# A fused attention and expert block: reordered projections, moved blanking, and down-router logits on four TensorE tiles

**Profiler page.** One profiled execution on the slowest core, in us unless ns is written; L12 is line 12 of the kernel. 1 busy time (PEld: TensorE's weight loads), 2 busy tenths in 40 slices (PEclk: granted clock), 3 DMA queues, 4 the chain that ended last, 5 costly groups with the idle time before them and its releaser, 6 DMA issues. The chain is left out here.

```text
span 1243.4 us, 32927 instructions
## 1 busy us (share of the span) xinstructions
PE 1014.7 (82%) x13642; PEld 543.6 (44%) x13650; DVE 762.9 (61%) x1428; ACT 572.1 (46%) x1077; POOL 230.0 (18%) x369
## 2 busy tenths in 40 slices
PE   3888888888888887778999688888888887659998
PEld 1712222222222222268898443333333332459987
DVE  6498877878778781332243777777777770433323
ACT  1104666666666667544231002655555557335211
POOL 5312061542702000100100432112222000100000
PEclk9658999999999999999999776999999999899988
DMA  7100000000000000000000082000000000000000
GB/s 170 35 1 1 1 10 1 10 9 0 9 1 0 0 0 1 1 5 4 3 2 3 20 160 25 2 10 10 10 10 3 9 10 9 11 4 4 2 11 27
DMA packets 77768, 18.74 MB, mean 15 GB/s; under 512 B 67712, under 2 KB 76928, under 8 KB 77248
## 3 DMA queue, kind: packets, MB, share of 16 engines
q1 hardware_dynamic: 76320, 16.39, 7.1%
q10 hardware_dynamic: 1312, 0.43, 0.2%
HBM read 9.48 MB, written 5.24 MB: 12 GB/s over the span
## 5 line engine op out<-in xcount | busy, mean ns | idle before, releaser
L780 ACT ACTIVATE probs<-score 128x512 f32<-128x512 f32 (+3 forms) x896 | 436.4, 553 | 342.9 <-PE score L628 210.7
L810 DVE TENSOR_REDUCE mx<-unit 128x1 f32<-128x1024 f32 x256 | 301.0, 1218 | 35.4 <-PE unit L692 34.8
L692 PE MATMUL unit<-kt,qt_max 56*128 56x512 bf16 (+3 forms) x896 | 247.4, 385 | 68.7 <-DVE mx L806 30.2
L628 PE MATMUL score<-qt,kt 56*128 56x512 bf16 (+3 forms) x896 | 266.2, 362 | 29.3 <-ACT probs L780 23.8
L655 PE MATMUL weighted<-probs,v_aug 128*32 128x512 f32 (+3 forms) x1792 | 223.3, 570 | 11.0 <-ACT ysum L770 7.1
L806 DVE CUSTOM_DVE_ANT_0 masked<-unit,late 128x128 bf16<-128x128 f32 (+7 forms) x256 | 183.1, 754 | 34.2 <-PE unit L692 32.3
L692 PEld LDWEIGHTS unit<-kt,qt_max 56*128 56x128 bf16 x896 | 54.1, 95 | 286.3 <-DVE mx L810 127.8
L628 PEld LDWEIGHTS score<-qt,kt 56*128 56x128 bf16 x896 | 70.5, 93 | 141.9 <-ACT probs L780 107.8
L589 POOL COPY v_aug<-qkv 128x256 f32<-128x256 f32 x14 | 5.6, 401 | 389.7 <-PE weighted L655 389.7
L655 PEld LDWEIGHTS weighted<-probs,v_aug 128*32 128x32 f32 x1792 | 36.5, 108 | 60.4 <-issue 38.2
L1077 PE MATMUL pair<-fa,hid 64*64 64x64 f32 x1024 | 59.9, 282 | 2.8 <-DVE fb L1164 2.8
(11 more groups left out here) (177 smaller groups left out, 1333.6 us busy)
## 6 DMA issues: line engine op xcount, KB each, us to landing
scratch_qkv<-rows SPq DMA_DIRECT2D x8, 384.0 KB, 3.4
qkv<-scratch_qkv SPq DMA_DIRECT2D x32, 96.0 KB, 3.1
x<-in_L_attn_a_x SPq DMA_DIRECT2D x4, 256.0 KB, 6.6
wd<-in_L_ffn_W_down SPq DMA_DIRECT2D x1, 1024.0 KB, 12.3
router_dn<-router_dn SPq DMA_DIRECT2D x1, 1024.0 KB, 6.8
scratch_y<-y SPq DMA_DIRECT2D x8, 128.0 KB, 4.5
yrows<-scratch_y SPq DMA_DIRECT2D x8, 128.0 KB, 2.1
out<-x SPq DMA_DIRECT2D x8, 128.0 KB, 1.9
```

Source lines behind the costliest of these rows:

```text
L628: ins = nc.tensor.matmul(score[u % 3][:, off:BANK], kt[par][rows, g // 2, kb * P:kb * P + P], qt[par][rows, g // 2, qh * BANK + off:(qh + ...
L692: ins = nc.tensor.matmul(ubuf[:, h:end], qt_max[rows, pair, t * P:t * P + P], kt[par_prep][rows, pair, h:end], start=True, stop=True)
L780: nc.scalar.activation(probs[:, u % NP, off:BANK], score[u % 3][:, off:BANK], ACT.Exp, scale=scale).then_inc(probs_ready, 1)
L810: nc.vector.reduce_max(mx[:, pair, t, g:g + 1], ubuf[:, 0:width], AXX).then_inc(unit_done, 1)
```

**Timings so far.**

| what | value |
|---|---|
| median of 3 runs (lowest to highest) | 1244.81 us (1239.94 to 1256.96) |
| the profiled execution's own time | 1245.16 us |
| its span in the trace | 1243.4 us |
| TensorE busy | 1014.7 us (82%) |
| VectorE busy | 762.9 us (61%) |
| ScalarE busy | 572.1 us (46%) |
| GpSimd busy | 230.0 us (18%) |
| mean granted TensorE clock | 0.933 |

**Task.**

```python
x = x + attn_a(layernorm(x))        # 16 heads of 8, inner layernorm with ln_g, ln_b, then Wq, Wk, Wv and biases
x = x + ffn(layernorm(x))
x = x + attn_b(layernorm(x))        # causal, 16 heads of 8, one qkv kernel
x = x + ffn(layernorm(x))           # the same weights again
# ffn: x is seen as tokens of 1024 = 32 x 32 values
def kmoe(x_flat, W_router, A, B, scale, bias):      # 64 experts, top 2
    logits = x_flat @ W_router.T
    vals, idx = top_k(logits, 2)
    probs = softmax(vals)
    Y = einsum('nkoi,nij,nkpj->nkop', A[idx], x_flat.reshape(-1, d1, d2), B[idx])
    return einsum('nkop,nk->nop', Y, probs).reshape(n, -1) * scale + bias
h = gelu(kmoe(tokens, W_up, A_up, B_up, ...))       # 32x32 -> 64x64
y = kmoe(h, W_down, A_down, B_down, ...)            # 64x64 -> 32x32; its logits contract over 4096 values
```

**Patch.**

- First projection, loads: the norm weights are queued first among ScalarE's loads and have a semaphore of their own, as have the biases; the projection weights are queued directly after x, and the router weights only after all of x has landed.
- First projection, TensorE: the router transposes are interleaved with the projection's tiles from the eighth tile on, in place of following them all.
- Blanking: a call now blanks the buffers of one parity. The first projection blanks parity 0 before the normalisation, the second after it; parity 1 is blanked at the start of each attention. The causal masks are made in the first attention and no longer in the first projection.
- Down logits: even steps of the contraction accumulate in partitions 0 to 63, odd ones in partitions 64 to 127, for both token halves, each half in a PSUM bank of its own. The turn multiplies by a matrix of two stacked identities, which sums the two parts.

```diff
 STACK = 64
 ROUTED = 17
 CHUNKS, CH = 4, TILES // 4
-CONSTANTS, BLANKS = 7, 10
+CONSTANTS, BLANKS = 8, 5
 STACK_USED = 56
...
         self.split_link, self.mid_done, self.mid_moved = (self.sem(c, n) for n in ("split_link", "mid_done", "mid_moved"))
-    def load_constants(self, act, const):
+    def load_constants(self, act, ln_in, bias_in, rest_in):
         a = self.a
+        act.dma_start(self.ln_g[:], a["L0_attn_a_ln_g"].rearrange("(p o) -> p o", o=1)).then_inc(ln_in, 16)
+        act.dma_start(self.ln_b[:], a["L0_attn_a_ln_b"].rearrange("(p o) -> p o", o=1)).then_inc(ln_in, 16)
         for n, k in enumerate(("bq", "bk", "bv")):
-            act.dma_start(self.b_qkv[:, n * D:(n + 1) * D], a["L0_attn_a_" + k].partition_broadcast(P)).then_inc(const, 16)
-        act.dma_start(self.ln_g[:], a["L0_attn_a_ln_g"].rearrange("(p o) -> p o", o=1)).then_inc(const, 16)
-        act.dma_start(self.ln_b[:], a["L0_attn_a_ln_b"].rearrange("(p o) -> p o", o=1)).then_inc(const, 16)
-        act.dma_start(self.b_qkv_b[:], a["L0_attn_b_qkv_bias"][0].partition_broadcast(P)).then_inc(const, 16)
-        act.dma_start(self.scale_up[:], a["L0_ffn_scale_up"].partition_broadcast(P)).then_inc(const, 16)
-        act.dma_start(self.scale_dn[:], a["L0_ffn_scale_down"].partition_broadcast(P)).then_inc(const, 16)
+            act.dma_start(self.b_qkv[:, n * D:(n + 1) * D], a["L0_attn_a_" + k].partition_broadcast(P)).then_inc(bias_in, 16)
+        act.dma_start(self.b_qkv_b[:], a["L0_attn_b_qkv_bias"][0].partition_broadcast(P)).then_inc(rest_in, 16)
+        act.dma_start(self.scale_up[:], a["L0_ffn_scale_up"].partition_broadcast(P)).then_inc(rest_in, 16)
+        act.dma_start(self.scale_dn[:], a["L0_ffn_scale_down"].partition_broadcast(P)).then_inc(rest_in, 16)
         for half in range(2):
             act.dma_start(self.bias_up[64 * half:64 * half + 64, :],
-                          a["L0_ffn_bias_up"].rearrange("(o p) -> o p", p=F1)).then_inc(const, 16)
-        return 10 * 16
+                          a["L0_ffn_bias_up"].rearrange("(o p) -> o p", p=F1)).then_inc(rest_in, 16)
+        return 5 * 16
     def make_constants(self, pool, chain):
...
             nc.gpsimd.affine_select(out=m[:], in_=m[:], pattern=[[-1, P]], compare_op=ALU.not_equal,
                                     fill=1.0, base=0, channel_multiplier=1).then_inc(chain, 1)
         nc.gpsimd.memset(self.of_k[:], 0.0).then_inc(chain, 1)
+        pool.wait_ge(chain, 7)
+        nc.gpsimd.tensor_tensor(self.fold[:], self.ident[:, 0:64], self.ident[:, 64:P], ALU.add).then_inc(chain, 1)
         pool.wait_ge(chain, CONSTANTS)
         for g in range(4):
             nc.gpsimd.memset(self.of_k[32 * g:32 * g + 32, g % 2:g % 2 + 1], 1.0).then_inc(self.ks_made, 1)
...
         self.rest = self.sb(c, "rest", [P, 4 * TPB, HD])
         self.qkv_back = [self.sem(c, "qkv_back") for _ in range(QUADS)]
-    def blank_inputs(self, pool, blank, done):
+    def blank_inputs(self, pool, b, blank, done):
         nc = self.nc
-        for b in range(2):
-            nc.gpsimd.memset(self.k_stack[b][:], 0.0).then_inc(blank, 1)
-            nc.gpsimd.memset(self.q_stack[b][:], 0.0).then_inc(blank, 1)
-            nc.gpsimd.memset(self.v_aug[b][:], 0.0).then_inc(blank, 1)
-        pool.wait_ge(blank, done + 6)
-        for b in range(2):
-
-            nc.gpsimd.memset(self.k_stack[b][:, :, :, :, 0:2], 1.0).then_inc(blank, 1)
-            nc.gpsimd.memset(self.v_aug[b][:, :, :, :, HD:HD + 1], 1.0).then_inc(blank, 1)
+        nc.gpsimd.memset(self.k_stack[b][:], 0.0).then_inc(blank, 1)
+        nc.gpsimd.memset(self.q_stack[b][:], 0.0).then_inc(blank, 1)
+        nc.gpsimd.memset(self.v_aug[b][:], 0.0).then_inc(blank, 1)
+        pool.wait_ge(blank, done + 3)
+        nc.gpsimd.memset(self.k_stack[b][:, :, :, :, 0:2], 1.0).then_inc(blank, 1)
+        nc.gpsimd.memset(self.v_aug[b][:, :, :, :, HD:HD + 1], 1.0).then_inc(blank, 1)
     def values_of(self, qkv, i, par):
         return (self.v_aug[par][:, :, :, :, 0:HD].rearrange("p u t h e -> p (u t h) e"), qkv[:, i, :, 2 * HD:3 * HD])
...
             ROUTERS = 1 + F1 // 8 + 1 if first else 0
             BURST, BURST_END = (0, 0) if first else (50, 100)
             FIRST_QUAD = TPB if first else 0
+            STEPS = []
+            for t in range(TILES):
+                STEPS.append(("rows", t))
+                if first and t >= TPB - 1:
+                    STEPS.append(("router", t - TPB + 1))
+            STEPS += [("router", ROUTERS - 1)] * first
+            fills = lambda step: CHUNKS + STEPS.index(step) + 1
             @block.tensor
             def _(pe):
...
                     ins.then_inc(filled, 1)
                 if first:
                     pe.wait_ge(w_in, 3 * 16)
-                for t in range(TILES):
-                    if t % CH == 0:
-                        pe.wait_ge(by_act, t // CH + 1)
-                    if t >= 4:
-                        pe.wait_ge(by_dve, t - 3)
-                    nc.tensor.matmul(bank[4 + t % 4][:, 0:3 * D], xt[:, t, :], w[:], start=True,
-                                     stop=True).then_inc(filled, 1)
-                self.keep_clock(bank[0], BURST_END, self.identb[:])
-                for j in range(ROUTERS):
+                for kind, j in STEPS:
+                    if kind == "rows":
+                        if j % CH == 0:
+                            pe.wait_ge(by_act, j // CH + 1)
+                        if j >= 4:
+                            pe.wait_ge(by_dve, j - 3)
+                        nc.tensor.matmul(bank[4 + j % 4][:, 0:3 * D], xt[:, j, :], w[:], start=True,
+                                         stop=True).then_inc(filled, 1)
+                        continue
                     b = bank[j % 4]
+                    pe.wait_ge(by_act, CHUNKS + j - 3)
                     if j == 0:
                         pe.wait_ge(routers_in, 3 * 16)
                         for r in range(TOKROWS):
                             ins = nc.tensor.transpose(b[:, r * 64:(r + 1) * 64], wu[:, r * D:(r + 1) * D],
                                                       self.ident[0:64, 0:64])
                     elif j < ROUTERS - 1:
-                        if j >= 4:
-                            pe.wait_ge(by_act, CHUNKS + j - 3)
                         wd_by_p = wd[:].rearrange("e (o p) -> e p o", p=F1)
                         for p in range(8):
                             for c in range(2):
...
                                                        wd_by_p[:, 8 * (j - 1) + p, 32 * c:32 * c + 32],
                                                        self.ident[0:64, 0:64], start=True, stop=True)
                     else:
-                        pe.wait_ge(by_act, CHUNKS + j - 3)
                         for g in range(4):
                             ins = nc.tensor.matmul(b[32 * g:32 * g + 32, 0:D1], bd[:], self.ident[0:32, 0:32],
                                                    start=True, stop=True)
                     ins.then_inc(filled, 1)
+                self.keep_clock(bank[0], BURST_END, self.identb[:])
             @block.scalar
             def _(act):
                 if first:
-                    total = self.load_constants(act, const)
+                    rest = self.load_constants(act, ln_in, bias_in, rest_in)
                 for j in range(CHUNKS):
                     act.wait_ge(filled, j + 1)
                     dst = xt[:, CH * j:CH * j + CH, :].rearrange("p t r -> p (t r)")
...
                         nc.scalar.activation(dst, bank[j][:], ACT.Identity).then_inc(by_act, 1)
                     else:
                         if j == 0:
-                            act.wait_ge(const, total)
+                            act.wait_ge(ln_in, 2 * 16)
                         nc.scalar.activation(dst, bank[j][:], ACT.Identity, bias=self.ln_b[:],
                                              scale=self.ln_g[:]).then_inc(by_act, 1)
...
                 dst, src = self.values_of(qkv, 0, 0)
                 nc.scalar.activation(dst, src, ACT.Copy).then_inc(v_built, 1)
                 for j in range(ROUTERS):
-                    act.wait_ge(filled, CHUNKS + TILES + j + 1)
+                    act.wait_ge(filled, fills(("router", j)))
                     b = bank[j % 4]
                     if j == 0:
                         dst, src = self.router_up[:].rearrange("p r e -> p (r e)"), b[:]
...
                     else:
                         dst, src = self.bias_dn[:], b[:, 0:D1]
                     nc.scalar.activation(dst, src, ACT.Copy).then_inc(by_act, 1)
+                if first:
+                    act.wait_ge(rest_in, rest)
             @block.gpsimd
             def _(pool):
                 if first:
                     self.make_constants(pool, self.made)
+                    self.blank_inputs(pool, 0, self.made, blanked - BLANKS)
                 self.layernorm_pool(pool, s, twice=first)
```

(43 more changed lines are left out.)

**Outcome.** New time over old: 0.972, so faster.

The kernel after the change took 1214.01 us as a median of 4 runs (1206.04 to 1228.72), beside 1250.29 us for the kernel before on the same chip (4 runs, 1239.94 to 1256.96). The ratio is 0.972, with a 95% interval of 0.965 to 0.980: faster by about 35 us.

What follows compares the result with a forecast made beforehand. The prediction took TensorE to work to each stage's end, held back by what reaches it last from elsewhere. Gains of 16.5 + 5 + 12 - 0.3 = 33 us gave 1212 us, range 1200 to 1226.

Steps and rivals of the forecast that it cites:

- The blanking beside the normalisation: Both projections: moving GpSimd's memsets away from the last normalisation chunk takes about 8.3 us off the path twice, 16.5 us.
- the wait for the constants: First projection: ScalarE's table load, at 22.16 us after all constants, should stop waiting with the norm weights queued first.
- the 5 us for the interleaved router transposes: First projection: filling TensorE's waits with router transposes, part of them at the higher clock, gains an estimated 5 us.
- the clock of 0.50 behind it: First projection: 15.1 us of router transposes stood behind the matmuls at 1.2 GHz; part would run at the higher clock.
- The delay that the prediction allowed for: First projection: the later router loads hold back some of the estimated 5 us; no separate size given.
- The four tiles: Down logits in each mixture: four 64x64 tiles take 8 us instead of 14, 12 us less; wider copy returns 0.3 us.
- The rival: Down logits: tiles writing the same partitions run one after the other, about 28 us a stage; slower overall given 0.03.
- The 1258 us: Whole kernel: time if logits tiles serialise, 28 us more in all, and late router loads eat the first projection's gain.
- The second blanking: Attention: about 5 us of GpSimd memsets before a stack needed much later; may slow VectorE's first copies.

**Why the prediction was right, and which of its terms was not.**

The time came out as forecast: 1212 us predicted, from 1244.8 us for the kernel before and 33 us of gains; 1214 us measured, beside 1250.3 us. The kernel became faster because three stretches of the path became shorter: the first projection by 10.9 us at an equal granted clock (53.78 us in the second of two profiles of the kernel before, to 42.85 us), the second by 9 to 11 us (38.08 and 39.89 us in the two, to 28.85), and the down logits with their turn by 6.5 us in each mixture (15.01 to 8.52). Together that is 33 to 35 us, beside the 35 us of the ratio. About half of it is a VectorE operation in each projection that no longer waits 8.5 us for GpSimd's memsets, in the first projection only together with the new order of the loads; 13 us are the down logits on four tiles.

**The blanking beside the normalisation: the mechanism was right.** The prediction took 8.3 us off the path in each projection, because the last chunk of four tiles took 9.39 us beside GpSimd's memsets and other chunks 1.1 us. After the change it took 1.12 us. With half of the memsets put back beside it, it took 5.0 us in both projections, and the attentions started 4.6 and 5.2 us later. The wait is one and not many: beside all memsets the first of the chunk's four operations took 8.82 us instead of 0.34, and the second waited with it, while the last two were as quick as ever. In the first projection the first operation began 0.09 us after the first memset and ended at 24.96 us, 0.07 us after the last large memset. Six large memsets ran back to back, and it got no turn between them. Beside half of them it took 4.44 us and again ended within 0.1 us of the last large one. VectorE's statistics, in contrast, take 0.87 us for four tiles with or without memsets beside them, and its copies out of PSUM 0.69 us. The Trainium skill states this in "SBUF — State Buffer", section "Who interferes with whom": an operation such as `tensor_scalar` in a mode that uses both ports and a GpSimd operation exclude each other, the second one fully blocks, and an operation with one SBUF input outside those modes does not contend. The trace agrees: the blocked operation lasts as long as the large memsets do (8.82 us beside 8.8 us of them, 4.44 us beside 4.4 us, 0.34 us beside none), and the statistics did not slow down.

**In the first projection it was not a term of its own.** The prediction counted 8.3 us for the chunk, provided that the wait for the constants went too. The runs showed how hard that condition was: with the blanking moved alone, the first matmul came at 25.82 us instead of 25.94, because ScalarE waited for every constant until 23.6 us; with the new order of the loads alone it came at 24.32 us, because the chunk lasted until 23.9 us; with both it came at 15.78 us. So the 10.2 us are the work of both together. Of them 1.8 us come from x itself, whose last chunk VectorE could take up at 10.42 us instead of 12.22, and about that lead, 1.6 us, is all that the loads alone brought.

**The step that failed is the 5 us for the interleaved router transposes.** The prediction took TensorE's idle time in the projection and the clock of 0.50 behind it as what the interleaving would win. Put back behind the projection, with all else as in after, the transposes made the attention start at 41.67 us instead of 42.85: the interleaving costs 1.2 us. A pair of one tile and one group of transposes takes 2.19 us in the timeline of after (24.16 to 26.35 us), while in a row a tile takes 0.64 us (from one weight load to the next) and a group of transposes 1.22 us (9.80 by 8). That is 0.33 us more for each pair, about 2.6 us for eight, against the 2.03 us wait that it fills. This accounts for 0.6 of the 1.2 us; the rest was not resolved, and both starts are of single executions. The Trainium skill's "TensorEngine Tiling (Array Packing)", section "Tiling Modes", says that a change of the tiling mode drains the engine; the tiles use the whole array and the transposes 64x32 of it, and the extra 0.33 us agrees with that, but no run here separates the drain from other costs of alternating.

**The clock was not a property of that order either.** The transposes behind the projection ran at 0.50, or 1.2 GHz, in two of five profiles with the old start of the projection, and took 13.88 us; in the other three they ran at 1.00, or 2.4 GHz, and took 9.80 us. In the first profile of the kernel before, TensorE had been busy for 4.5 of the first 25.9 us and for 13.2 of the next 15.2 us, in which the clock fell; in the second profile of the same kernel it had been busy for 4.6 and 13.2 us of the same stretches, and the clock did not fall. In the three profiles whose first matmul came at 20 us or before, the clock did not fall in this stage. Whether the earlier start prevents the fall stays open: two of five against none of three does not settle it. The delay that the prediction allowed for, by router weights that are loaded later, did not come: the transposes began at 22.66 us, in turn with the tiles.

**The four tiles were right, and a little better than priced.** The down logits were to run on four 64x64 tiles of TensorE instead of two. Predicted were 8 us instead of 14 for each stage, at 31 ns a record as in the up logits; measured were 7.22 us instead of 14.19, 28 ns a record. The price was high because the 2.0 us of the 64 up-logit records hold the 0.27 us of the last one; without it both run at 27 ns. With this part alone in the old kernel both stages took 8.52 us with their turn, as in after. The change also gives each half of the array's rows a PSUM bank of its own, where before both wrote one bank, and this alone could have halved the time if the two tiles had waited for each other there. They had not: on the whole array a record of 384 columns takes 320 ns in a row (0.64 us a tile of two records), so 107 ns for 128 columns; 55 ns is about half of that and 28 ns about a quarter, as two and four tiles side by side would give.

The rival, that tiles with the same output partitions run one after the other, was priced at 28 us a stage, which is what no overlap at all would take (256 records of 107 ns); 7.22 us rules it out. The 1258 us put on it do not come out of its own terms: 1244.8 us and 28 us, less the 8.3 us of the second projection, are about 1264 us. The Trainium skill's same page, sections "Tiling Modes" and "Restrictions and Gotchas", says that 64x64 tiles work independently and that different row tiles must not use one PSUM bank at once. The trace agrees with the independence. On the bank no run here shows a cost: the kernel before had both halves of the rows in one bank, and ran at 55 ns.

**The second blanking cost nothing.** Moved into the attention, its memsets ran beside VectorE's copies out of PSUM, which took 0.69 us each as before. The first attention with the mixture up to the down logits took 541.9 us with the blanking moved alone and 542.4 and 544.6 us in the two profiles of before, and the second attention 423.0 us beside 420.3 and 431.2 us.

**The total agrees more closely than its terms.** For the first projection the prediction had 13.3 us (8.3 and 5) and the runs showed 10.9; for the second 8.3 and 9 to 11; for the down logits 11.7 and 13.0. The interleaving's 5 us were not there, and what made up for them was not in the sum: the earlier x, a quicker pace of the logits, and 1.4 us in the second projection's matmuls (10.49 us instead of 11.91). These matmuls began at a granted clock of 0.50 (1.2 GHz) in before, after TensorE had been idle for 8.74 us, and at 1.00 (2.4 GHz) in after, after 0.27 us. That the errors cancel is luck, and so is an agreement within 2 us when single runs of after spread from 1206 to 1229 us.

**What to carry to other kernels.**

Before a slow step is priced by its own length, look for what else ends at about the same time: here a VectorE chunk until 25.5 us and a wait for constants until 22.2 us, with about 2 us of work behind it, hid each other, and removing one of them alone was worth 0.1 or 1.6 us, both 10.2. Before GpSimd's memsets are put beside VectorE, see which operation runs there: the normalisation from SBUF to SBUF (f32) waited for a whole run of them, while the statistics and the copies out of PSUM lost nothing. When a profile shows a stage at the lower clock, take a second profile before the clock is put down to the order of the work, and compare stages, not only totals: here the same kernel varied by 11 us in one attention.

**What the runs showed of the hardware that was not expected.**

- One VectorE operation that began 0.09 us after a run of back-to-back GpSimd memsets waited for all of the large ones: 8.82 us beside six, 4.44 us beside three, 0.34 us beside none.
- The granted clock differs between executions of one unchanged kernel, in the same stage: the router transposes ran at 0.50 in one profile of before and at 1.00 in the other, and the second attention at means of 0.93 and 0.89, with 420.25 and 431.17 us. What decides it was not found.
- At half the clock the f32 router transposes took 13.88 us instead of 9.80, a factor of 1.42 and not 2, so part of their time does not follow TensorE's clock.
- Four 64x64 tiles, of which two write the same partitions in different PSUM banks, ran at 28 ns for an f32 record of 128 columns, a quarter of the 107 ns on the whole array. Two tiles that shared one bank ran at 55 ns, half of it.
- Alternating whole-array matmuls with transposes on a part of the array cost 0.33 us for each pair.
